# ScalarE asks for a set of activation functions only where another or an unknown one is held

## The chip, the cores and the metric

The kernel runs on one core of one Trainium2 chip. The metric is the device time of one execution in microseconds (us); less is better. In the profile, PE is TensorE (PEld its weight loads), DVE is VectorE, ACT is ScalarE, POOL is GpSimd, and SP is SyncE, which issues most of the transfers.

## What is computed

The input is x, 8 x 512 x 128 in fp32: 4096 tokens of 128 features. Twelve blocks follow each other, four layers of (half a feed-forward block, a mixer, half the feed-forward block again), each on the layer-normed x and added back to it:

```python
for layer in range(4):
    x = x + 0.5 * ffn[layer](layernorm(x))
    x = x + mixer[layer](layernorm(x))
    x = x + 0.5 * ffn[layer](layernorm(x))
```

- ffn 0: 16 gated experts with SiLU (top 2 by sigmoid scores) and a shared one; ffn 1: 12 experts, top 2, with exact GELU, and a shared one; ffn 2: 8 experts, top 2, SiLU, and a shared one; ffn 3: ReLU with two low-rank additions.
- mixer 0: a gated state-space scan (SiLU, softplus, 16 decays exp(-a dt)); mixer 1: sums over time of cosines and sines, weighted with an exponential, an RMS norm and a SiLU gate; mixer 2: linear attention; mixer 3: a running softmax-like scan (exp, ln), sigmoid gates, then a squared-ReLU block.

So nearly every block needs ScalarE functions of two kinds: exp and ln (the layer norm alone takes 1/sqrt as exp(-0.5 ln v)), and one of SiLU, sine, GELU or sigmoid. These are kept in different **sets**; an ACT_TABLE_LOAD on ACT makes one of them the active one. Square, copy, abs, identity and ReLU are in each of them.

## The kernel before, in words

x lies in SBUF with the features on the partitions. The tokens are eight chunks of 512 columns, and each block goes over the eight chunks. The five engines each run their own written list of instructions, and order between them is kept by semaphores (`wait_ge`). An engine never passes over an instruction that waits. The program has three parts:

- **Old stages 0 to 2** (`OLD`): ffn 0 (`ffn`, by `stage_loop` a loop of seven chunks and one written out; each of its nine jobs for a chunk has one SiLU on ACT, L1199), mixer 0 (`mix_stage` with `front0` and `back0`: step c runs the front of chunk c + 1 merged with the back of chunk c; a loop of three pairs of steps, the rest written out), ffn 0 again. While ffn 0 works on a chunk, the norm and the routing of the next one (`prologue`) are spread between its jobs.
- **The middle** (`middle`), all written out from the list `MIDDLE_PARTS`, in five rounds. A round is a step over the eight chunks in which several parts are merged: `combine` and mixer 1 (`front1`, `back1`) in the second round, `combine` and mixer 2 (`mix2`) in the fourth, and in rounds one to four the norm and the routing of the sparse ffn (`route_a`, `route_b`), whose shared expert takes one GELU or SiLU for each half (L1349). After each routing come the tiles of the experts (`tile_part`: ht, gu, tr), 73 or 71 of 128 tokens. The tiles use a single set throughout.
- **Old stages 9 to 11**: ffn 3 (ReLU, four jobs for each chunk), mixer 3 (`mix_stage` with `front3`, `middle3` and `back3`, so three chunks are in work at once), ffn 3 again.

ACT asks for its sets in two ways. Where the functions are exp, ln, or SiLU and sine, the text has a request by hand ahead of them, each time and whatever is held, for example in `norm_rstd`, the second half of every layer norm:

```python
nc.scalar.preload_act_table_set(NORM_SET)                                        # L1165
act.wait_ge(p.sem, p.value(c, f"var{n}"))
run(dst, PS[:, bank, :], ACT.Ln, bias=eps).then_inc(a.mark(f"lnv{n}"), 1)        # L1167
act.wait_ge(a.sem, a.value(c, f"lnv{n}"))
run(dst, dst, ACT.Exp, scale=-0.5).then_inc(a.mark(f"rstd{n}"), 1)               # L1169
```

For SiLU in ffn 0 and in the shared experts and tiles, GELU and sigmoid there is none, and the compiler sets a load directly before the activation that needs one, under the activation's own line (L1199, L1209, L1226, L1349, L1369). A request by hand is always a load in the program.

Lines that matter below: L1160 the square of the norm, L1285 to L1289 abs, sine and cosine of mixer 1 (`sin0` to `sin3`), L1296 its squares, L1271 and L1274 its gate (SiLU, exp), L1301 to L1305 its RMS norm, L1343 the exp of the routing weights, L1245 and L1252 the decays of mixer 0, L1418 to L1423 and L1412 to L1415 the exps of mixer 3 (`ab`, `eab`, `e12`), L1435 the squares of its squared ReLU, L1209 every copy out of PSUM, the sigmoids too. The names that stand in the rows for SBUF (MT, WB, vb, hid) are shared by the tiles of several parts.

Of the kernel before, what the change touches and what calls it, by code (L numbers as in the profile page):

```python
# [42 lines left out]
NORM_SET = "natural_log_exp_and_others"  # L43
SILU_SET = "silu_and_others"


# [288 lines left out]
def build(nc, x_in, small_in, w0_in, w1_in, w2_in, w3_in, sel_in, idx_in, b1_in, out, hs_d, y_d, bias_d):  # L335
    ctx = ExitStack()
    with ctx:
# [199 lines left out]

        def stage_loop(eng, s, layer, body):

            with eng.Fori(0, B - 1) as c:  # L540
                body(c, (s, c + 1))
            body(B - 1, None)

        def mix_stage(eng, layer, front, back, middle=None):
# [12 lines left out]
            for c in range(-last, 0):  # L557
                step(c, c % 2)
            pairs = (B - last) // 2
            with eng.Fori(0, pairs) as two:  # L560
                step(two * 2, 0)
                step(two * 2 + 1, 1)
            for c in range(2 * pairs, B):
                step(c, c % 2)
# [588 lines left out]
        def _(act):  # L1153
            run = nc.scalar.activation
            eps = epsc[:, 0:1]

            def norm_square(steps, c, n="", bank=A_BANK, dst=sq[:, :]):
# [4 lines left out]
            def norm_rstd(steps, c, n="", bank=B_BANK, dst=sq[:, :]):  # L1162

                p, a, d = steps
                nc.scalar.preload_act_table_set(NORM_SET)  # L1165
                act.wait_ge(p.sem, p.value(c, f"var{n}"))
                run(dst, PS[:, bank, :], ACT.Ln, bias=eps).then_inc(a.mark(f"lnv{n}"), 1)  # L1167
                act.wait_ge(a.sem, a.value(c, f"lnv{n}"))
                run(dst, dst, ACT.Exp, scale=-0.5).then_inc(a.mark(f"rstd{n}"), 1)  # L1169

            def prologue(s, c, part):
                kind, layer = STAGES[s]
                steps = prologues[s]
                p, a, d = steps
                if part == "square":
                    norm_square(steps, c)
                if part == "rstd":
                    norm_rstd(steps, c)
                if part == "gexp" and layer == 0:
                    nc.scalar.preload_act_table_set(NORM_SET)  # L1180
                    e = EXPERTS[layer]
                    act.wait_ge(d.sem, d.value(c, "ltok"))
                    run(tk[:, 12, :, 0:e], ltok_view(layer)[:, :, e:2 * e], ACT.Exp, scale=-1.0)\
                        .then_inc(a.mark("gexp"), 1)

            def ffn(s, layer):
                J = JOBS[layer]
                func = {0: ACT.Silu, 3: ACT.Relu}[layer]
                for part in pro_parts(layer):
                    prologue(s, 0, part)  # L1190

                def body(c, pro):
# [10 lines left out]
                stage_loop(act, s, layer, body)  # L1203

# [12 lines left out]
            def front0(c, part, odd):  # L1217
                p, a, d = mixes[0]
                norm0_parts(0, c, part)
                if part == "xz_copy":  # L1220
                    copy_of(c, mixes[0], "xc", P_BANK, M0["XC"][:, 1:T + 1], "xcp")
                    nc.scalar.preload_act_table_set(SILU_SET)
                    copy_of(c, mixes[0], "z", Q_BANK, pair(0, 6, odd), "sz", ACT.Silu)
                if part == "xs":
                    act.wait_ge(d.sem, d.value(c, "c2"))
                    run(pair(0, 4, odd), TF, ACT.Silu).then_inc(a.mark("xs"), 1)  # L1226
                if part == "xd_copy":
                    copy_of(c, mixes[0], "xd", N_BANK, M0["xd"], "xds")
                if part == "soft":
                    nc.scalar.preload_act_table_set(NORM_SET)  # L1230

                    copy_of(c, mixes[0], "dtpre", V_BANK, M0["v"], "v", ACT.Identity, bias=smallc("a0_bdt"))
                    act.wait_ge(a.sem, a.value(c, "v"))
                    run(M0["av"], M0["v"], ACT.Abs).then_inc(a.mark("av"), 1)
                    act.wait_ge(a.sem, a.value(c, "av"))
                    run(TF, M0["av"], ACT.Exp, scale=-1.0).then_inc(a.mark("ev"), 1)
                    act.wait_ge(a.sem, a.value(c, "ev"))
                    run(M0["av"], TF, ACT.Ln, bias=epsc[:, 3:4]).then_inc(a.mark("lv"), 1)
                    copy_of(c, mixes[0], "C", P_BANK, pair(0, 8, odd), "Cs")

            def back0(c, part, odd):
                p, a, d = backs[0]
                fd = mixes[0][2]
                if part.startswith("decay"):
                    nc.scalar.preload_act_table_set(NORM_SET)  # L1245
                    if part == "decay0":
# [10 lines left out]
            def front1(f, c, part):  # L1257
# [11 lines left out]
                if part == "gate":  # L1269
                    after(d, c, "g3")  # L1270
                    nc.scalar.preload_act_table_set(SILU_SET)  # L1271
                    run(sg, sg, ACT.Silu).then_inc(a.mark("sg"), 1)
                    after(d, c, "cl1")
                    nc.scalar.preload_act_table_set(NORM_SET)  # L1274
                    run(M1T["p"], M1T["p"], ACT.Exp).then_inc(a.mark("p"), 1)

            def back1(f, c, part):
                p, a, d = back1_steps
                if part[:-1] == "sin":
# [4 lines left out]
                    after(d, c, f"r{m}")  # L1284
                    nc.scalar.preload_act_table_set(SILU_SET)  # L1285
                    run(cos, r, ACT.Abs).then_inc(a.mark(f"abs{m}"), 1)
# [13 lines left out]
                if part == "rs":  # L1300
                    nc.scalar.preload_act_table_set(NORM_SET)  # L1301
                    after(d, c, "t")
# [35 lines left out]
            def route_b(f, c, part):  # L1338
                n, layer = f * B + c, FFNS[f]
                p, a, d = routeB_steps  # L1340
                if part == "gexp":
                    after(d, n, "diff")
                    nc.scalar.preload_act_table_set(NORM_SET)  # L1343
# [13 lines left out]
            def tile_part(f, t, part):  # L1357
# [7 lines left out]
                if part == "gu":  # L1365
                    after(on["g"], g, "g")
                    if g > 1:
                        after(on["hid"], g - 2, "hid")
# [25 lines left out]
            def front3(c, part, odd):  # L1394
# [7 lines left out]
                if part == "kv_copy":  # L1402
                    copy_of(c, mixes[3], "k", P_BANK, pair(3, 7, odd), "ks")
                    copy_of(c, mixes[3], "v", Q_BANK, pair(3, 9, odd), "vs")
                if part == "r_copy":
                    copy_of(c, mixes[3], "r", R_BANK, pair(3, 11, odd), "sr", ACT.Sigmoid)

            def middle3(c, part, odd):
                p, a, d = middles

                def exps(*which):
                    nc.scalar.preload_act_table_set(NORM_SET)  # L1412
                    for name, made, t in which:
# [3 lines left out]
                if part == "ab":  # L1417
                    nc.scalar.preload_act_table_set(NORM_SET)  # L1418
                    act.wait_ge(d.sem, d.value(c, "db"))
                    run(AB, AB, ACT.Exp).then_inc(a.mark("ab"), 1)  # L1420
# [8 lines left out]
            def back3(c, part, odd):  # L1429
# [17 lines left out]
                if part == "rc_gate":  # L1447
                    copy_of(c, backs[3], "rc", S_BANK + 1, M3["rcs"], "src", ACT.Sigmoid)

# [5 lines left out]
            p, a, d = prep  # L1455
            nc.scalar.preload_act_table_set(NORM_SET)
            run(sv[:, 0:NS], small("a0_alog"), ACT.Exp).then_inc(a.mark("ealog"), 1)
# [11 lines left out]
            for s in OLD:  # L1469
# [5 lines left out]
                else:  # L1475
                    act.wait_ge(x_ready, s * B + X0)
                    mix_stage(act, layer, *((front0, back0) if layer == 0 else (front3, back3, middle3)))

# [988 lines left out]
```

## Time and profile before

| | |
|---|---|
| median of 3 runs | 3363.25 us (3360.75 to 3364.12) |
| the profiled execution: its own time | 3363.08 us |
| its span, first to last instruction | 3361.3 us |
| PE, DVE, ACT, POOL busy | 2656.3, 1877.0, 1663.7, 549.3 us |
| mean granted clock of TensorE | 0.882 of full speed |

The busy time of an engine is a sum over its instructions; it doesn't tell whether anything waited for them. A row of the timeline is one instruction (or a few alike): its start, how long it took, engine, line, operation, what it writes and reads, and in brackets how long the engine stood idle before it and what ended that. The chain of waits is followed back from the last instruction; it reaches back to 655 us of the span and ends there, so the first stages are read from the timeline.

### The profile page before, as it was taken

Reading aid. Unit: us, or ns where it says so; the run is one execution under the profiler, and the core shown is the slowest. Engines: PE = TensorE matmul, PEld = TensorE weight load, DVE = VectorE, ACT = ScalarE, POOL = GpSimd, SP = SyncE. Lnnn points to the kernel's source line nnn. Section 1 sums busy time; section 2 is a strip of 40 time slices with the busy share of each in tenths; the row PEclk is TensorE's granted clock in tenths of the full one; section 3 lists DMA queues with packets and bytes.
Section 4 is the critical chain, followed back from the end, with each engine's and each line's share of the span. In section 5 each row is a group of like instructions: output and inputs, shape, how many; then the busy total and the mean of one; then the engine's idle time right before and its main releaser. Section 6 shows DMA issues by size and latency. Waiting matters only on the chain.

```text
span 3361.3 us, 38759 instructions
## 1 busy us (share of the span) xinstructions
PE 2656.3 (79%) x9027; PEld 1378.3 (41%) x9058; DVE 1877.0 (56%) x4151; ACT 1663.7 (49%) x2616; POOL 549.3 (16%) x553
## 2 busy tenths in 40 slices
PE   6998767699986996677767987699776997856569
PEld 2443222244442774233325764377443774312223
DVE  5675888766634334788863324333234333577746
ACT  3444666444354443676753435344353442377643
POOL 0000000000024331012133323433023340000000
PEclk9998888799987997888878989799687999877779
DMA  9100000000001111000021121111111111000000
GB/s 402 78 0 0 0 0 0 0 0 0 0 21 34 49 49 39 6 20 18 8 78 44 49 73 53 37 53 46 43 33 35 53 49 50 0 0 0 0 3 22
DMA packets 82631, 121.85 MB, mean 36 GB/s; under 512 B 16045, under 2 KB 69833, under 8 KB 80292
## 3 DMA queue, kind: packets, MB, share of 16 engines
q1 hardware_dynamic: 64932, 85.76, 7.8%
q0 software_dynamic: 17536, 34.13, 3.0%
q8 instruction: 76, 1.25, 0.1%
q14 instruction: 87, 0.71, 0.1%
HBM read 57.68 MB, written 64.50 MB: 36 GB/s over the span
## 4 chain that ended last, share of the span: by engine, by line
PE 47%; DVE 13%; ACT 12%; issue 5%; DMA 2%; POOL 1%; SPq 0%; DVEq 0%; ACTq 0%; POOLq 0%
PE PS L1019 12%; PE PS L1038 6%; PE PS L1027 3%; PE PS L717 3%; ACT L1165 3%; PE PS L725 2%; DVE MT L1691 2%; PE PS L733 2%; PE PS L966 2%; PE PS L1005 2%; PE PS L955 2%; DVE WB L1700 1%; POOL hs_scratch L1494 1%; DVE MT L1847 1%; ACT sq L1167 1%
## 5 line engine op out<-in xcount | busy, mean ns | idle before, releaser
L1494 POOL DMA_INDIRECT hs_scratch<-rows,posi x256 | 261.9, 1023 | 1698.7 <-DVE tcol L1904 1031.7
L2058 DVE TENSOR_TENSOR hm<-ge,PS 128x384 f32<-128x384 f32 (+1 forms) x292 | 157.1, 538 | 399.6 <-ACT ge L1369 326.8
L1501 POOL DMA_INDIRECT y_scratch<-yv,yi x292 | 283.7, 971 | 526.1 <-DVE yi L2069 516.9
L1199 ACT ACTIVATE actb<-PS,SM 128x512 f32<-128x512 f32 x144 | 98.9, 687 | 259.2 <-PE PS L717 202.5
L1019 PE MATMUL PS<-WA,hT 128*128 x600 | 223.9, 496 | 1.2 <-ACT hT L1364 1.0
L1374 ACT ACTIVATE hmT<-PS 128x384 f32<-128x384 f32 x292 | 143.1, 490 | 139.5 <-PE PS L1027 139.5
L1019 PE MATMUL PS<-WB,hT 128*128 x568 | 209.2, 492 | 2.2 <-ACT hT L1364 0.8
L1369 ACT ACTIVATE ge<-PS 128x384 f32<-128x384 f32 (+1 forms) x292 | 139.3, 477 | 132.2 <-PE PS L1019 131.9
L1364 ACT ACTIVATE hT<-PS 128x128 f32<-128x128 f32 x292 | 80.9, 277 | 223.7 <-PE PS L1005 223.7
L2067 DVE TENSOR_SCALAR yv<-PS,got 128x128 f32<-128x128 f32 x292 | 102.4, 351 | 146.2 <-PE PS L1043 83.4
L796 PE MATMUL PS<-MT,SM 128*128 128x512 f32 x256 | 149.0, 666 | 28.5 <-DVE MT L1755 27.8
L1005 PE MATMUL PS<-SM,got 128*128 128x128 f32 x292 | 90.0, 308 | 84.7 <-DMA got<-hs_scratch 84.7
L717 PE MATMUL PS<-H,WB 128*128 (+1 forms) x288 | 152.1, 610 | 5.2 <-DVE GB L1621 3.3
L1662 DVE SCALAR_TENSOR_TENSOR vb<-PS,SM,actb 128x512 f32<-128x512 f32 x128 | 96.0, 750 | 92.6 <-PE PS L725 75.2
L725 PE MATMUL PS<-H,WB 128*128 (+1 forms) x288 | 147.1, 592 | 0.0
L1027 PEld LDWEIGHTS PS<-SM,hm 128*128 128x128 f32 (+1 forms) x876 | 112.0, 139 | 84.1 <-issue 49.5
L1165 ACT ACT_TABLE_LOAD x112 | 143.7, 1283 | 1.9
L1027 PE MATMUL PS<-SM,hm 128*128 128x128 f32 (+1 forms) x876 | 143.5, 273 | 0.0
L733 PE MATMUL PS<-hid,WB 128*128 128x512 f32 x288 | 141.9, 592 | 0.0
L1019 PEld LDWEIGHTS PS<-WA,hT 128*128 128x128 f32 x600 | 112.2, 207 | 44.2 <-issue 5.4
L1038 PE MATMUL PS<-WA,hmT 128*128 x900 | 125.6, 276 | 0.7 <-DVE yi L2069 0.5
L1019 PEld LDWEIGHTS PS<-WB,hT 128*128 128x128 f32 x568 | 98.2, 193 | 56.1 <-issue 18.6
(381 smaller groups left out, 5550.5 us busy)
## 6 DMA issues: line engine op xcount, KB each, us to landing
hs_scratch<-WA SPq DMA_DIRECT2D x12, 2112.0 KB, 41.4
got<-hs_scratch SPq DMA_DIRECT2D x292, 66.0 KB, 1.8
back<-y_scratch SPq DMA_DIRECT2D x32, 512.0 KB, 4.0
WA<-in_w SPq DMA_DIRECT2D x1, 7296.0 KB, 21.0
WB<-in_w SPq DMA_DIRECT2D x1, 4736.0 KB, 15.0
y_scratch<-yv,yi POOLq DMA_INDIRECT x292, 2.2
hs_scratch<-rows,posi POOLq DMA_INDIRECT x256, 2.3
bias<-bias_scratch SPq DMA_DIRECT2D x150, 0.8 KB
```

Source lines behind the costliest of these rows:

```text
L717: mm(PS[:, G_BANK + j % 2, :], wg[:, j * P:(j + 1) * P], h, start=True, stop=True)\
L725: mm(PS[:, U_BANK + j % 2, :], wu[:, j * P:(j + 1) * P], h, start=True, stop=True)\
L733: mm(PS[:, Y_BANK, :], wd[:, jj * P:(jj + 1) * P], hid[:, jj % HID, :], start=jj == 0, stop=jj == J - 1 and layer > 1).then_inc(y_added, 1)
L796: mm(PS[:, R_BANK, :], small("ident"), STATES[n % 4], start=n == 0, stop=n == NS - 1)\
L1005: nc.tensor.transpose(PS[:, TH_BANK, 0:P], got[:, slot, 0:P], small("ident")).then_inc(on["th"].mark("th"), 1)
L1019: last = mm(out, hT[:, odd, :], w[:, bass.ds(e * (2 * fw) + k * fw, fw)], start=True, stop=True)
L1027: last = nc.tensor.transpose(PS[0:n, TR_BANK, k * P:(k + 1) * P], hm[:, odd, k * P:k * P + n], small("ident"))
L1038: last = mm(out, hmT[0:n, odd, k * P:(k + 1) * P], w[0:n, bass.ds(e * (3 * P) + (WAT[layer]["down"] + k * P), P)], start=k == 0, stop=laye ...
L1165: nc.scalar.preload_act_table_set(NORM_SET)
L1494: pool.indirect_dma_start(hs_d[:, :], bass.IndirectOffsetOnAxis(ap=posi[:, c % 2, t, k:k + 1], axis=0), rows[:, c % 2, k, t, :], None).the ...
L1501: pool.indirect_dma_start(y_d[:, :], bass.IndirectOffsetOnAxis(ap=yi[:, g % SENT:g % SENT + 1], axis=0), yv[:, g % SENT, :], None, bounds_ ...
L2058: v.tensor_tensor(hm[:, odd, 0:fw], ge[:, odd, 0:fw], PS[:, 2 + odd, 0:fw], ALU.mult)\
```

## The change

ACT's text keeps a note, `held`, of the set it asked for last. `use_set(name)` asks only if another one is noted; `forget()` clears the note where a loop begins and where it ends, since the text of a loop's body stands once for all its rounds. All requests by hand go through it, and the activations that had none get one (`SILU_SET`, `GELU_SET`, `SIGMOID_SET`), so the compiler adds none of its own.

```diff
+        def stage_loop(eng, s, layer, body, forget=lambda: None):
             with eng.Fori(0, B - 1) as c:
+                forget()
                 body(c, (s, c + 1))
+            forget()
             body(B - 1, None)
...
+            held = [None]
+            def use_set(name):
+                if held[0] != name:
+                    act.preload_act_table_set(name)
+                    held[0] = name
+            def forget():
+                held[0] = None
...
-                nc.scalar.preload_act_table_set(NORM_SET)
+                use_set(NORM_SET)
                 act.wait_ge(p.sem, p.value(c, f"var{n}"))
...
                     for j in range(J):
+                        if layer == 0:
+                            use_set(SILU_SET)
                         act.wait_ge(hid_ready, n0 + (j - behind(j, J, 2) + 1 + CREDIT))
                         act.wait_ge(g_ready, n0 + (j + 1))
...
                     kw = {"bias": smallc("bg1", j)} if layer == 1 else {}
+                    use_set(GELU_SET if layer == 1 else SILU_SET)
                     after(p, n, f"g{j}")
...
                 if part == "rc_gate":
+                    use_set(SIGMOID_SET)
                     copy_of(c, backs[3], "rc", S_BANK + 1, M3["rcs"], "src", ACT.Sigmoid)
```

`mix_stage` gets the same two calls of `forget` around its loop. The other requests (the gates and sines of mixer 1, the decays, the routing's exp, mixer 3's exps, SiLU in `front0`, the tiles' GELU or SiLU, the other sigmoid) change in the same way. Nothing else in the program changes, and the other four engines' lists stay as they are.

On ACT, in mixer 3's loop (`middle3`, `back3`): before, from the last square of the squared ReLU to the first sigmoid.

```order
L1435 ACTIVATE H<-hid 128x512
L1412 ACT_TABLE_LOAD
L1414 REGISTER_ALU
L1415 ACTIVATE MT<-MT 128x512
L1414 REGISTER_ALU
L1415 ACTIVATE MT<-MT 128x512
L1208 REGISTER_ALU
L1209 ACT_TABLE_LOAD
L1209 ACTIVATE hid<-PS 128x512
```

The change, the same stretch.

```order
L1457 ACTIVATE H<-hid 128x512
L1436 REGISTER_ALU
L1437 ACTIVATE MT<-MT 128x512
L1436 REGISTER_ALU
L1437 ACTIVATE MT<-MT 128x512
L1167 ACT_TABLE_LOAD
L1226 REGISTER_ALU
L1227 ACTIVATE hid<-PS 128x512
```

Every load is now under the line of `use_set`, L1167. The one ahead of the two exps is gone, and the one for the sigmoid stands ahead of the register instruction of its wait.

On ACT, at the end of a chunk of mixer 1 in the middle: before, its last squares, the gate, the RMS norm and the shared expert's GELU.

```order
L1296 ACTIVATE MT<-MT 128x512 x2
L1271 ACT_TABLE_LOAD
L1272 ACTIVATE WB<-WB 128x512
L1274 ACT_TABLE_LOAD
L1275 ACTIVATE WB<-WB 128x512
L1301 ACT_TABLE_LOAD
L1303 ACTIVATE MT<-MT 128x512
L1305 ACTIVATE MT<-MT 128x512
L1349 ACT_TABLE_LOAD
L1349 ACTIVATE actb<-PS,SM 128x512
```

The change, the same stretch.

```order
L1315 ACTIVATE MT<-MT 128x512 x2
L1291 ACTIVATE WB<-WB 128x512
L1167 ACT_TABLE_LOAD
L1294 ACTIVATE WB<-WB 128x512
L1322 ACTIVATE MT<-MT 128x512
L1324 ACTIVATE MT<-MT 128x512
L1167 ACT_TABLE_LOAD
L1369 ACTIVATE actb<-PS,SM 128x512
```

The gate's SiLU finds the sines' set held and the RMS norm the gate's exp; two of four loads are left out.

On ACT, in ffn 0's loop: before, the routing's exp of the next chunk between two jobs.

```order
L1180 ACT_TABLE_LOAD
L1182 ISA
L1183 ACTIVATE tk<-LT 128x64
L1196 REGISTER_ALU
L1199 ACT_TABLE_LOAD
L1199 ACTIVATE actb<-PS,SM 128x512
```

The change, the same stretch.

```order
L1167 ACT_TABLE_LOAD
L1198 ISA
L1199 ACTIVATE tk<-LT 128x64
L1167 ACT_TABLE_LOAD
L1214 REGISTER_ALU
L1217 ACTIVATE actb<-PS,SM 128x512
```

Both loads stay; the second now stands ahead of the waits of the job that follows.

## Rows read from the trace of the kernel before

**Rows 1.** The page: span, busy time by engine.

```profile
span 3361.3 us, 38759 instructions
...
PE 2656.3 (79%) x9027; PEld 1378.3 (41%) x9058; DVE 1877.0 (56%) x4151; ACT 1663.7 (49%) x2616; POOL 549.3 (16%) x553
```

**Rows 2.** ACT's groups by line: busy us, mean ns, idle before and its releasers.

```profile
L1165 ACT ACT_TABLE_LOAD x112 | 143.7, 1283 | 1.9
...
L1199 ACT ACT_TABLE_LOAD x42 | 53.9, 1283 | 21.8 <-DVE hid L1662 14.2 <-PE PS L717 7.3
...
L1456 ACT ACT_TABLE_LOAD x1 | 1.3, 1283 | 11.0 <-DMA SEL<-in_sel 11.0
```

**Rows 3.** Busy time by stretch; after the engines: PE clock, DMA share, GB/s.

```profile
37.00:288.00 251.00, 240.92 (x604) 101.17 (x612) 165.40 (x362) 108.27 (x134) 0.00 (x0) 1.00 0.24 104
288.00:655.00 367.00, 255.93 (x503) 89.56 (x510) 309.69 (x384) 222.14 (x287) 0.00 (x0) 0.83 0.00 0
2451.00:2458.00 7.00, 6.83 (x28) 4.05 (x29) 3.56 (x16) 1.79 (x3) 5.32 (x6) 1.00 0.40 123
```

**Rows 4.** Timeline of ACT in the first mix stage: start us, us, what, idle before.

```profile
431.83 1.28 ACT L1245 ACT_TABLE_LOAD   x1
...
440.55 1.95 ACT L1252 ACTIVATE MT<-WB,sv 128x512 f32<-128x512 f32 x3 [7.43 <-DVE actb L1691]
```

**Rows 5.** Timeline, one chunk of the second middle round, the sines.

```profile
1542.86 1.23 DVE L1847 TENSOR_TENSOR_SCAN MT<-ones,MT 128x512 f32<-128x512 f32 x1
...
1544.01 1.14 ACT L1296 ACTIVATE MT<-MT 128x512 f32<-128x512 f32 x2
```

**Rows 6.** Timeline, the same chunk's end.

```profile
1576.39 0.69 DVE L1691 TENSOR_TENSOR MT<-PS,MT 128x512 f32<-128x512 f32 x1
...
1577.68 1.28 ACT L1301 ACT_TABLE_LOAD   x1
...
1580.30 0.69 DVE L1691 TENSOR_TENSOR MT<-MT,WB 128x512 f32<-128x512 f32 x1 [3.22 <-ACT MT L1305]
```

**Rows 7.** Timeline, one chunk of the fourth middle round.

```profile
2461.11 0.63 ACT L1169 ACTIVATE sq<-sq 128x512 f32<-128x512 f32 x1
...
2461.75 1.28 ACT L1165 ACT_TABLE_LOAD   x1
...
2462.51 1.16 PE L884 MATMUL PS<-SM,hs 128*128 128x128 f32 x8 [2.36 <-DVE hs L1521]
...
2464.30 0.58 ACT L1209 ACTIVATE MT<-PS 128x512 f32<-128x512 f32 x1
```

**Rows 8.** Timeline, one chunk of the last mix stage.

```profile
3046.73 1.28 ACT L1165 ACT_TABLE_LOAD   x1
...
3049.39 1.28 ACT L1165 ACT_TABLE_LOAD   x1
3049.40 0.69 DVE L1691 TENSOR_TENSOR vb<-PS,vb 128x512 f32<-128x512 f32 x1 [1.44 <-ACT vb L1169]
...
3052.06 0.69 DVE L1521 TENSOR_TENSOR WB<-PS,sq 128x512 f32<-128x512 f32 x1 [0.66 <-ACT sq L1169]
...
3055.61 3.78 PE L1093 MATMUL PS<-WB,WA 128*128 128x512 f32 x4 [0.73 <-DVE WB L1700]
...
3059.18 1.92 PE L1076 MATMUL PS<-sq,SM 128*128 128x512 f32 x2
...
3060.70 1.28 ACT L1165 ACT_TABLE_LOAD   x1
...
3065.65 1.28 ACT L1412 ACT_TABLE_LOAD   x1
...
3068.22 0.69 DVE L1691 TENSOR_TENSOR MT<-MT,AA 128x512 f32<-128x512 f32 x1 [0.73 <-ACT MT L1415]
```

**Rows 9.** The chain of waits, first and last of its 49 removed loads.

```profile
1338.79 1.28 ACT L1285
...
3211.70 1.28 ACT L1412
```

More of the change, by code:

```diff
@@ L44 @@
 SILU_SET = "silu_and_others"
+GELU_SET = "gelu_and_others"
+SIGMOID_SET = "sigmoid_and_others"
 def tiles_of(layer):
@@ L536, in sent_by, with mix_stage @@
             return 16 * ((last - slot + SENT - 1) // SENT)
-        def stage_loop(eng, s, layer, body):
+        def stage_loop(eng, s, layer, body, forget=lambda: None):
             with eng.Fori(0, B - 1) as c:
+                forget()
                 body(c, (s, c + 1))
+            forget()
             body(B - 1, None)
-        def mix_stage(eng, layer, front, back, middle=None):
+        def mix_stage(eng, layer, front, back, middle=None, forget=lambda: None):
             runs = [(back, BACK[layer])] + ([(middle, MIDDLE[layer])] if middle else []) + [(front, FRONT[layer])]
@@ L560, in mix_stage @@
             with eng.Fori(0, pairs) as two:
+                forget()
                 step(two * 2, 0)
                 step(two * 2 + 1, 1)
+            forget()
             for c in range(2 * pairs, B):
@@ L1179, in prologue @@
                 if part == "gexp" and layer == 0:
-                    nc.scalar.preload_act_table_set(NORM_SET)
+                    use_set(NORM_SET)
                     e = EXPERTS[layer]
@@ L1201, in body @@
                             prologue(*pro, part)
-                stage_loop(act, s, layer, body)
+                stage_loop(act, s, layer, body, forget)
             def copy_of(c, steps, product, bank, dst, name, func=ACT.Copy, src=None, **kw):
@@ L1221, in front0 @@
                     copy_of(c, mixes[0], "xc", P_BANK, M0["XC"][:, 1:T + 1], "xcp")
-                    nc.scalar.preload_act_table_set(SILU_SET)
+                    use_set(SILU_SET)
                     copy_of(c, mixes[0], "z", Q_BANK, pair(0, 6, odd), "sz", ACT.Silu)
                 if part == "xs":
+                    use_set(SILU_SET)
                     act.wait_ge(d.sem, d.value(c, "c2"))
@@ L1229, in front0 @@
                 if part == "soft":
-                    nc.scalar.preload_act_table_set(NORM_SET)
+                    use_set(NORM_SET)
                     copy_of(c, mixes[0], "dtpre", V_BANK, M0["v"], "v", ACT.Identity, bias=smallc("a0_bdt"))
@@ L1244, in back0 @@
                 if part.startswith("decay"):
-                    nc.scalar.preload_act_table_set(NORM_SET)
+                    use_set(NORM_SET)
                     if part == "decay0":
@@ L1270, in front1 @@
                     after(d, c, "g3")
-                    nc.scalar.preload_act_table_set(SILU_SET)
+                    use_set(SILU_SET)
                     run(sg, sg, ACT.Silu).then_inc(a.mark("sg"), 1)
                     after(d, c, "cl1")
-                    nc.scalar.preload_act_table_set(NORM_SET)
+                    use_set(NORM_SET)
                     run(M1T["p"], M1T["p"], ACT.Exp).then_inc(a.mark("p"), 1)
@@ L1284, in back1 @@
                     after(d, c, f"r{m}")
-                    nc.scalar.preload_act_table_set(SILU_SET)
+                    use_set(SILU_SET)
                     run(cos, r, ACT.Abs).then_inc(a.mark(f"abs{m}"), 1)
@@ L1300, in back1 @@
                 if part == "rs":
-                    nc.scalar.preload_act_table_set(NORM_SET)
+                    use_set(NORM_SET)
                     after(d, c, "t")
@@ L1342, in route_b @@
                     after(d, n, "diff")
-                    nc.scalar.preload_act_table_set(NORM_SET)
+                    use_set(NORM_SET)
                     run(tcol[:, 5, :], tcol[:, 4, :], ACT.Exp).then_inc(a.mark("gexp"), 1)
@@ L1366, in tile_part @@
                     after(on["g"], g, "g")
+                    use_set(GELU_SET if layer == 1 else SILU_SET)
                     if g > 1:
@@ L1411, in exps @@
                 def exps(*which):
-                    nc.scalar.preload_act_table_set(NORM_SET)
+                    use_set(NORM_SET)
                     for name, made, t in which:
@@ L1417, in middle3 @@
                 if part == "ab":
-                    nc.scalar.preload_act_table_set(NORM_SET)
+                    use_set(NORM_SET)
                     act.wait_ge(d.sem, d.value(c, "db"))
@@ L1447, in back3 @@
                 if part == "rc_gate":
+                    use_set(SIGMOID_SET)
                     copy_of(c, backs[3], "rc", S_BANK + 1, M3["rcs"], "src", ACT.Sigmoid)
@@ L1455, in _ @@
             p, a, d = prep
-            nc.scalar.preload_act_table_set(NORM_SET)
+            use_set(NORM_SET)
             run(sv[:, 0:NS], small("a0_alog"), ACT.Exp).then_inc(a.mark("ealog"), 1)
@@ L1476, in _ @@
                     act.wait_ge(x_ready, s * B + X0)
-                    mix_stage(act, layer, *((front0, back0) if layer == 0 else (front3, back3, middle3)))
+                    mix_stage(act, layer, *((front0, back0, None) if layer == 0 else (front3, back3, middle3)), forget)
         @block.gpsimd
```

## The prediction

> **What bounds the kernel now.** I read the page first [rows 1]: PE is busy for 2656.3 us of 3361.3, ACT for 1663.7. So no removal on ACT counts by itself; it counts where PE or DVE stands and waits for ACT. Next, ACT's groups [rows 2]: a table load takes 1283 ns in every group, the 112 of the norm (L1165) alone 143.7 us. There are eighteen groups of loads, from that one down to the single L1456, and their counts add up to 390, or 500 us. Third, stretches [rows 3], and last the timeline of one chunk for each part, with the chain of waits beside it, to see which load had a waiter.
>
> In ffn 0 PE is busy for 240.92 of 251 us, so ACT has slack. In the first mix stage DVE is busy for 309.69 of 367. In the second and fourth middle rounds and in the last mix stage the chain runs through DVE, ACT and PE in turn: there a load can be on the path.
>
> **What is removed.** I matched each load of before with the change's list, with the loops unrolled. 129 go and 2 are added (ahead of the last chunk in both ffn 0 stages), 263 stay. So ACT loses 127 x 1.283 = 163 us of work. By part: 4 around ffn 0's starts, 28 in the first mix stage, 7, 30, 7 and 15 in the four middle rounds, 38 in the last mix stage. The chain of waits holds 14 of the second round, 8 of the fourth and 27 of the last mix stage, 49 in all and 57.9 us [rows 9]; after 655 us, where the chain begins, no other removed load is on it. That is the ceiling from the chain, because behind each load another waiter may be late.
>
> **The last mix stage**, 38 loads. A full chunk loses five, of which [rows 8] have the four that someone waits for:
> - 3046.73 and 3049.39 stand ahead of two norms for which DVE waits, 1.44 us at 3049.40 and 0.66 at 3052.06. Without them the first norm ends at 3048.08, just behind DVE's scan, so 1.30 of the 1.44 comes back; the second ends 2.56 earlier, which takes away 0.64 of the 0.66. Together 1.94.
> - 3060.70: its Ln starts at 3061.98; late next is the product L1076, which ends at 3059.18 + 1.92 = 3061.10 and moves along with the 1.94. So 0.85 comes back, not 1.28.
> - 3065.65: the exps behind it hold DVE up by 0.73 at 3068.22; 0.70 comes back.
> - The fifth (L1412 ahead of the first two exps) lies in time in which ACT waits for DVE anyway: nothing.
>
> Together 3.49 of 6.4 us, and the chain has six such chunks: 20.9. The partial steps at both ends have one load with a waiter, then two, each worth its 1.28: 3.8. Sum 24.8.
>
> **The second middle round**, 30 loads. At a chunk's end [rows 6] DVE has made L1303's input by 1576.39 + 0.69 = 1577.08, so the Ln could follow the exp at once, and DVE's wait of 3.22 shrinks by the load's 1.28. That is so in five of the eight chunks (in two others DVE is later, in the last the load stays): 5 x 1.3 = 6.5. The gate's load ahead of it only moves ACT to where DVE is later. The load between the first two sines also goes, in seven chunks, but the second square of [rows 5] needs the scan that ends at 1542.86 + 1.23 = 1544.09. It would end at about 1544.70 instead of 1545.15: 7 x 0.5 = 3.5. The routing's exp (L1343): not on the chain, 0. Sum 10.
>
> **The fourth round**, 15 loads. The load at 2461.75 stands between two norms [rows 7]. Without it ACT's copy would not start 1.28 earlier: its product L884 ends at 2462.51 + 1.16 = 2463.67, against 2464.30 now. So 0.6 in each of six chunks, and 1.5 in the first, which loses two: 5.0.
>
> **Everything else: 0.** First mix stage: DVE covers it; the decays' load lies in an idle time of 7.43 us [rows 4]. If that cover were gone the bound would be 28 x 1.28 = 36. First and third rounds: none of their 14 is on the chain. ffn 0: the loads at L1199 no longer wait before they start; they stood idle for 7.3 us on PE's account [rows 2], at most that comes back, and PE's 240.92 of 251 hides it. The two added loads lie in ACT's wait for the next chunk. Nothing is added on another queue, and no new wait is made.
>
> **Sum.** 24.8 + 10 + 5.0 = 39.8. The profiled execution took 3363.08 us, 0.2 under the median of the runs, so about **3323 us**. A measurement of this kernel can tell some 0.2% (7 us) from no change.
>
> **A rule against the row.** A removed load shows no pause around itself: the Exp before ends at 2461.11 + 0.63 = 2461.74, the load starts at 2461.75 [rows 7]. The Trainium skill, page ScalarE: Activation LUTs, section What ACT_TABLE_LOAD costs, gives 1283 ns for the load, as the rows do, and a drain of about 1380 ns more for every switch to a different set. If each load on the path brought that too, the sum would be 2.07 times mine, an estimate of 82 us by that page. But it speaks of a different set, while the removed loads ask for the one that is held. The rows show that such a load costs its full 1.28 too, and no drain, so I stay with 1.28.
>
> **The rivals.**
> - **The clock takes part of it back.** Six of the last stage's chunks and the fourth round's chunks each have the same pattern of clock; work that is shifted by half a microsecond can fall into the lower level. Then the fourth round gives nothing and the second little: 3363.1 - 24.8 = 3338, and 3345 if the last mix stage loses a quarter as well. Against it: what moves is ACT's and DVE's more than PE's.
> - **More comes back.** L1093 takes 3.78 us and L1076 1.92 [rows 8], both at 1.2 GHz, after PE stood idle. Shorter waits may leave it at 2.4 GHz: up to 1.9 + 0.9 = 2.8 us in each of six chunks, 17 us: 3306. The chain's whole 57.9 gives 3305. On this side, too, stands the Trainium skill, page TensorE: Matmul & The Clock Gate, Part 1: by default the clock is throttled and activity releases it. No row here shows a denser mix stage.
> - **Slower.** In the fourth round PE runs from 2451 to 2458 at a clock of 1.00, busy for 6.83 us of 7 [rows 3]. If the shifted phase put that stretch at 1.2 GHz, each chunk would take 6.8 us longer, eight 55, and the result is 3363.1 - 39.8 + 55 = 3378. It decides from six chunks on, where 41 us outweigh the gain. Against it: PE's idle time ahead of that stretch isn't made longer.
> - **It doesn't do what it says.** If a removed load cost nothing because its set was held, or the compiler put it back, the time would stay at 3363. The rows have 1283 ns for held sets as well, and the change's list has no second kind of load.
>
> **How the numbers follow.** My forecast, all terms within about 8 us: 0.52. Part given back (3333 to 3347): 0.20. More (3303 to 3314): 0.21. Nothing, within 0.2%: 0.03. Slower: 0.04. The range of 8 in 10 leaves out the last two, the far end of the first rival and of the second: **3302 to 3344**. Faster by over 0.2%: 0.93; within 0.2%: 0.03; slower: 0.04.
>
> **What would show it.** Loads 263 instead of 390 in the groups, ACT busy for about 1501 us. In the last mix stage each full step shorter by 3.5 us and DVE's waits of 1.44 and 0.73 nearly gone; the second round's DVE wait of 3.22 down to about 1.9; the fourth round's step shorter by 0.6; ffn 0, first mix stage, rounds one and three and all tiles as long as before. The prediction is wrong if the first mix stage moves by more than 3 us, if the waits go but the steps keep their length (then the clock or a later waiter took it), or if a load that stays takes other than 1.28 us.

## The result, and the profile after

The changed kernel takes **3317.0 us** (median of 3 runs, 3313.9 to 3317.8) against 3363.25 before: a ratio of 0.9857, interval 0.9842 to 0.9871, or 46 us. The forecast was 3323 in a range of 3302 to 3344. A second set of runs of the change (e11 below) gave 3315.7 and 0.9867 (0.985 to 0.9883).

From the page of the changed kernel: the span, busy time by engine, the chain of waits by engine, and ACT's group of table loads (busy us, mean ns, idle before).

```profile
span 3315.2 us, 38643 instructions
...
PE 2652.3 (80%) x9027; PEld 1373.1 (41%) x9058; DVE 1874.5 (57%) x4151; ACT 1492.9 (45%) x2489; POOL 549.1 (17%) x553
...
PE 48%; DVE 16%; ACT 8%; issue 5%; DMA 2%; POOL 1%; SPq 0%; DVEq 0%; ACTq 0%; POOLq 0%
...
L1167 ACT ACT_TABLE_LOAD x263 | 337.4, 1283 | 78.7 <-DVE WB L1723 40.1
```

Beside [rows 1, 2]: PE and DVE do what they did (2652.3 and 1874.5 us busy), and ACT has lost 170.8 us. There are 263 loads, all under the line of `use_set`, and one takes 1283 ns as before. The 127 loads that went are 163 us. The other 8 us are a first thing that the forecast didn't have: most activations that follow each other at once overlap by 0.09 or 0.10 us, and a load between them prevents it. So the rows that follow show loads worth up to 1.4 us, not 1.28.

Where the 46 us came from is best seen stage by stage. I took the starts of the stages from ACT's timelines of all the kernels and subtracted. A stage starts with its first norm square; the two mix stages and what follows the last one start with the norm's first Ln, the tiles with the first copy of `ht`, and the first ffn 0 with its first SiLU; the last stage ends with its last activation. The columns stand for one profiled execution each, in us:

| stage | before | after | change again (e11) | e1: nothing removed | forecast of the difference | difference |
|---|---|---|---|---|---|---|
| ffn 0, twice | 520.8 | 520.9 | 521.4 | 521.5 | 0 | 0 |
| first mix stage | 366.3 | 364.5 | 363.6 | 368.2 | 0 | -1.8 |
| rounds one and three | 316.7 | 316.9 | 316.0 | 317.3 | 0 | 0 |
| **second round** | 472.6 | 458.35 | 458.45 | 472.4 | -10 | **-14.25** |
| **fourth round** | 228.1 | 225.1 | 225.2 | 225.2 | -5 | **-3.0** |
| tiles, four times | 866.5 | 867.5 | 867.6 | 866.0 | 0 | +1.0 |
| ffn 3, twice | 214.5 | 214.45 | 215.2 | 215.1 | 0 | 0 |
| **last mix stage** | 328.9 | 300.6 | 299.6 | 326.8 | -24.8 | **-28.4** |

One step of the last mix stage in the changed kernel, which answers to [rows 8]; its first norm square starts at 3016.73, where that of [rows 8] starts at 3043.74, so two rows are compared after 27.01 is taken off those of before.

```profile
3016.73 0.60 ACT L1176 ACTIVATE vb<-PS 128x512 f32<-128x512 f32 x1 [5.32 <-PE PS L1105]
3017.34 1.28 ACT L1167 ACT_TABLE_LOAD   x1
...
3018.64 1.06 ACT L1442 ACTIVATE WB<-WB 128x1024 f32<-128x1024 f32 x1
...
3019.60 0.67 ACT L1183 ACTIVATE vb<-PS,epsc 128x512 f32<-128x512 f32 x1
...
3020.96 0.69 DVE L1714 TENSOR_TENSOR vb<-PS,vb 128x512 f32<-128x512 f32 x1
...
3022.88 0.68 DVE L1544 TENSOR_TENSOR WB<-PS,sq 128x512 f32<-128x512 f32 x1
...
3025.39 1.15 ACT L1437 ACTIVATE MT<-MT 128x512 f32<-128x512 f32 x2 [2.23 <-DVE MT L1718]
...
3026.40 3.78 PE L1099 MATMUL PS<-WB,WA 128*128 128x512 f32 x4 [1.66 <-DVE WB L1723]
...
3029.98 1.92 PE L1082 MATMUL PS<-sq,SM 128*128 128x512 f32 x2
...
3031.93 0.69 ACT L1183 ACTIVATE sq<-PS,epsc 128x512 f32<-128x512 f32 x1 [0.45 <-PE PS L1082]
...
3033.31 0.69 DVE L1714 TENSOR_TENSOR fin<-PS,sq 128x512 f32<-128x512 f32 x1 [3.00 <-ACT sq L1185]
...
3035.48 1.13 ACT L1437 ACTIVATE MT<-MT 128x512 f32<-128x512 f32 x2
...
3037.34 0.69 DVE L1714 TENSOR_TENSOR MT<-MT,AA 128x512 f32<-128x512 f32 x1
```

The load that stays (3017.34) is the one after the sigmoids. The Ln at 3019.60 starts before the exp of 3018.64 ends at 3019.70: that is the overlap. DVE's product with the first norm (3020.96) and with the second (3022.88) have no wait any more; [rows 8] had 1.44 and 0.66. Relative to the step's start they come 1.43 and 2.17 us earlier, the Ln of 3031.93 3.05 (against 3.8 for three loads, since it now waits 0.45 for PE's L1082), and DVE's product of 3037.34 3.87, with its wait of 0.73 gone. The next step starts 33.68 us after this one, against 37.54 before. DVE's long wait at 3033.31 is 3.00 us, where it was 3.86. PE's L1099 still takes 3.78 us here and L1082 1.92.

Not every step is like this one. All six full steps of before are 37.54 to 37.60 us long, with L1076 at 1.91. In the change two are 33.68 long, with L1082 (the same product) at 1.91; the other four are 33.05, 33.18, 32.82 and 33.25 long, and L1082 takes 1.02, 1.54, 1.02 and 1.42 in them. In the first and the fifth step:

```profile
2963.72 1.02 PE L1082 MATMUL PS<-sq,SM 128*128 128x512 f32 x2
...
3097.08 1.02 PE L1082 MATMUL PS<-sq,SM 128*128 128x512 f32 x2
```

The granted clock is 1.00 (2.4 GHz) during these two and 0.50 (1.2 GHz) during that of 3029.98. e2 and e11 below repeat the six lengths to within 0.02 us.

### The profile page after: what moved, and what is told of

Same layout as the page of the kernel before. It is cut to its first block, busy times and chain, and to the rows that moved or that the text cites. A ratio compares the mean times of both kernels' runs of the same rounds, so it can differ in the third digit from the quotient of the medians.

```text
span 3315.2 us, 38643 instructions
## 1 busy us (share of the span) xinstructions
PE 2652.3 (80%) x9027; PEld 1373.1 (41%) x9058; DVE 1874.5 (57%) x4151; ACT 1492.9 (45%) x2489; POOL 549.1 (17%) x553
## 4 chain that ended last, share of the span: by engine, by line
PE 48%; DVE 16%; ACT 8%; issue 5%; DMA 2%; POOL 1%; SPq 0%; DVEq 0%; ACTq 0%; POOLq 0%
PE PS L1025 12%; PE PS L1044 6%; PE PS L1033 3%; PE PS L723 3%; ACT L1167 3%; DVE MT L1714 2%; PE PS L731 2%; PE PS L739 2%; PE PS L972 2%; DVE WB L1723 2%; PE PS L961 2%; PE PS L1011 2%; DVE MT L1870 1%; POOL hs_scratch L1517 1%; PE PS L1099 1%
## 5 line engine op out<-in xcount | busy, mean ns | idle before, releaser
L1167 ACT ACT_TABLE_LOAD x263 | 337.4, 1283 | 78.7 <-DVE WB L1723 40.1
L802 PE MATMUL PS<-MT,SM 128*128 128x512 f32 x256 | 150.5, 672 | 28.5 <-DVE MT L1778 27.8
```

The source lines that it names most:

```text
L802: mm(PS[:, R_BANK, :], small("ident"), STATES[n % 4], start=n == 0, stop=n == NS - 1)\
L1167: act.preload_act_table_set(name)
```

## The experiments

First set: the loads put back, all parts but one. In e1 every request that stood in the old text is emitted again, whatever is held, and only the compiler's former loads are requests ahead of the waits; e2 to e4 and e8 free one part each.

```diff
+            FREE = ()              # e2 ("mix3",)  e3 ("mix1",)  e4 ("mix0",)  e8 ("mix2", "route")
-            def use_set(name):
+            def use_set(name, part=None):
-                if held[0] != name:
+                if held[0] != name or (part is not None and part not in FREE):
```

**e1, only the place changed** (392 loads).

> All requests of before stay (none is dropped because its set is held); only the requests that the compiler used to place itself (SiLU in ffn 0, GELU, sigmoid) are written ahead of the waits, as in the change. Theory (what counts are the dropped loads that had a waiter): same time as before, ratio 1.000 within 0.001, every part as long as before within 1 us. Rival (the earlier place of the written requests brings part of the gain): ffn 0 or the mix stages shorter, 3345 to 3358 us.

Measured: 3362.2 us, ratio 1.0004 (0.9994 to 1.0014). Asking ahead of the wait rather than behind it is worth nothing at the places where this change does it. Its last mix stage is 326.8 long and its fourth round 225.2, where before has 328.9 and 228.1: with the same loads in it, either stage can differ by 2 to 3 us. In the last mix stage 1.5 of the 2.1 us arise in two steps in which the product L1105 (L1099 before) takes 1.51 and 1.13 us instead of 2.07.

**e2, only mixer 3's requests free** (354 loads).

> Held sets are respected only in mixer 3 (38 loads fewer than e1). Theory: the whole 28 us that the last mix stage lost in the change come back here and nowhere else, 3335 us. Rival (the clock's phase gave a part of it, since the earlier parts had shifted): the stage loses only the 25 us that the path gives, or fewer, 3338 to 3345.

Measured: 3335.5 us, 0.9923 (0.9907 to 0.994); last mix stage 299.5, 27.3 under e1's. All of the change's gain in this stage comes from its 38 loads.

**e3, only mixer 1's requests free** (369 loads, 23 fewer than e1).

> Held sets are respected only in mixer 1's front and back, in the second middle round (23 loads fewer). Theory: 10 us of path time, the 14.3 measured in the change being 10 and the two chunks whose PE stretch happened to run at 1.2 GHz in the profile of before: 3349 to 3353 and a stage of 462 us give or take 4. Rival (the path time is 14): a stage of 458 us here too, and 472.6 in e1, e2 and e4, each within 1 us.

Measured: 3351.7 us, 0.9972 (0.9963 to 0.9982); second round 458.4, 14.0 under e1's, as in the whole change: the rival of the expectation, not its theory. The total is only 10 us down: the same execution lost 2.5 us in the fourth round (227.8 against e1's 225.2), where its loads are e1's.

**e4, only mixer 0's requests free** (364 loads).

> Held sets are respected only in mixer 0 (28 loads fewer, the most after mixer 3 and round two). Theory: DVE covers ACT there, so 0 to 2 us of 36 come back: 3361 to 3364 and a stage of 364.5 to 366.5 us. Rival (loads count in proportion to their number): 28 x 1.28 = 36 us, 3327.

Measured: 3359.0 us, 0.9993 (0.9983 to 1.0003), stage 365.2 against 368.2. Not to be told from no change by the total.

**e8, only the routing's and mixer 2's requests free** (356 loads).

> Held sets are respected only in mixer 2 and in the routing of the sparse ffns (36 loads fewer than e1: 15 of round four, 7 each of rounds one to three). Theory (0.6 us of path time in each chunk of the fourth round): that round 5 us shorter than the 225 to 228 us that it takes without the change, 220 to 223; the other rounds as before; 3355 to 3358. Rival (the clock takes it back): a stage of 225 as in the change, 3359 to 3362, ratio 1.000 within 0.001.

Measured: 3361.0 us, 0.9995 (0.9986 to 1.0004). The fourth round is 221.9, the shortest of all kernels and 3.2 below the change's own, with the same loads in it; the total is that of the rival. The timelines of the two run in step to within 0.25 us from the third chunk on; the 3.2 arise in the first two, in which PE is busy for 32.35 of 42 us in the change, at a mean granted clock of 0.58. The same two products of the round's first chunk, in the changed kernel:

```profile
2348.49 2.07 PE L848 MATMUL PS<-sq,SM 128*128 128x512 f32 x2 [0.69 <-ACT sq L1176]
...
2360.13 2.07 PE L909 MATMUL PS<-hs,MT 128*128 128x512 f32 x2 [0.37 <-ACT MT L1227]
```

and in e8:

```profile
2365.25 1.13 PE L848 MATMUL PS<-sq,SM 128*128 128x512 f32 x2 [0.69 <-ACT sq L1182]
...
2375.35 2.08 PE L909 MATMUL PS<-hs,MT 128*128 128x512 f32 x2 [0.37 <-ACT MT L1233]
```

L848 takes 2.07 us in the one and 1.13 in the other; L909, 2.07 and 2.08, is at the slower pace in both. In the second chunk L909 takes 2.06 in the change and 1.10 in e8. In windows of 17 to 20 us over those two chunks the granted clock is 0.59 and 0.58 in the changed kernel, 0.66 and 0.72 in e8. The loads in this round are the same in both, so the difference is one of the clock; what sets it, no run isolates.

**e5, a second load behind each of mixer 3's requests** (e1 with 48 more, 440 loads; between the two stands a wait for constants that is long satisfied).

```diff
+                if part == "mix3":
+                    act.wait_ge(consts, 6)
+                    act.preload_act_table_set(name)
```

> e1 with every request by hand of mixer 3 doubled: behind each of its 48 loads there is a second one. Theory (a load costs its 1.28 us in full where ACT is late, and the slack that swallowed part of the removed ones is used up): five of the six added loads of a full chunk are on the path, about 6.4 us in each of six chunks and 6 at the ends, a stage of 370 us (368 to 375), 3400 to 3408. Rival (a load of a held set is cheap in itself, or the loads' cost is shared out as in the removal, 4 us of 6.4): 350 to 358 in the stage, 3385 to 3392.

Measured: 3410.9 us, 1.0141 (1.0125 to 1.0156); last mix stage 377.1, 50.3 over e1's. A full step goes from 37.55 us (the distance of two reciprocals on DVE) to 44.00. It has six such requests, and five times 1.283 is 6.42: five lie on the path, and the sixth, ahead of the first two exps, shows next to nothing: ACT waited 0.65 us for DVE there in e1, and nobody waits for the rest. So a load more costs its full price where ACT is waited for and no slack is left, while the five that the change removes from a step bring 3.9, because the next waiter is late behind each.

Second set: one load for each chunk put back into the change.

**e11, the change again**, as the control of the next two.

> The change as it is, beside the two kernels of this call that put one load for each chunk back. Theory: 3317, the fourth round within 221.9 and 225.2 us, the last mix stage 300.6 within 0.5. Rival (the fourth round and the first mix stage scatter from run to run by up to 3 us and the change's total with them): the two stages differ from the first run of the change by over 1 us with the same program.

Measured: 3315.7 us. Second, fourth round and last mix stage as in its first profile (458.45, 225.2, 299.6); the first mix stage 363.6.

**e9, a load ahead of the first two exps of each step of mixer 3**, and **e10, ahead of the last two**.

```diff
                 def exps(*which):
+                    if which[0][0] == "ea":      # e10: "e1"
+                        forget()
                     use_set(NORM_SET)
```

> The change, with one load put back in each of mixer 3's eight middle steps: ahead of the first two exps (the former L1412 of 3052.66), for which the prediction took nothing. In the change's trace ACT now waits 2.23 us there for VectorE, and the load needs 1.28. Theory (only the slack at the place counts): last mix stage 300.6 within 0.5, total 3317. Rival (a load on ACT costs its time and the lost overlap wherever it stands): +11 us, 3328.

> The change, with one load put back in each of mixer 3's eight middle steps: ahead of the last two exps of a step (the former load of 3065.65). In the change's trace those exps end at 3036.61 and VectorE comes to their result at 3037.34, so 0.7 of the load's 1.28 + 0.1 has cover there, and behind the exps stand a load and the sigmoids, which are late by the whole 1.4. Theory (the first waiter decides, 0.7 for each chunk, as the prediction took it from the other side): +5 to +6 us, last mix stage 306. Rival (the sigmoids behind are waited for too): +11, 312. Rival 2 (slack again, nothing): 300.6.

Measured, e9: 3318.7 us, last mix stage 299.59 against the control's 299.61: eight loads, nothing. ACT's timeline of e9 shows the load in the wait that was 2.23 us long without it:

```profile
3024.83 1.28 ACT L1167 ACT_TABLE_LOAD   x1
3027.04 1.15 ACT L1439 ACTIVATE MT<-MT 128x512 f32<-128x512 f32 x2 [0.93 <-DVE MT L1720]
```

e10: 3325.9 us, last mix stage 306.5: +6.9 against the control, where +5 to +6 was expected. The full steps are longer by 0.82, 0.77, 0.25, 0.26, 1.19 and 0.87 us: L1082 takes 1.02 to 1.49 in all of them, while in the control two have 1.91. DVE's wait of [rows 8] (0.73, before `MT<-MT,AA`) is back, to the hundredth:

```profile
3041.66 1.28 ACT L1167 ACT_TABLE_LOAD   x1
...
3042.96 1.15 ACT L1439 ACTIVATE MT<-MT 128x512 f32<-128x512 f32 x2
...
3044.23 0.69 DVE L1716 TENSOR_TENSOR MT<-MT,AA 128x512 f32<-128x512 f32 x1 [0.73 <-ACT MT L1439]
```

The term "0.70 comes back" was of the right kind and size (0.69 on the mean of the six), and slack at the place of a load is what decides. In the totals e9 stands 3 us and e10 10 us above the control; each holds 3 us that arose elsewhere, though up to the last mix stage the two are the same program as the control. In e9 they are in the second round, 461.9 us long instead of 458.45. One chunk's four products L877 take 3.76 us there, and DVE waits 3.46 for them:

```profile
1563.66 3.76 PE L877 MATMUL PS<-MT,SM 128*128 128x512 f32 x4
...
1567.53 0.69 DVE L1716 TENSOR_TENSOR MT<-PS,MT 128x512 f32<-128x512 f32 x1 [3.46 <-PE PS L877]
```

The stretch around them (window, then busy time of PE, PEld, DVE, ACT, POOL, then the granted clock), in e9 and below it in the changed kernel:

```profile
1563.00:1567.00 4.00, 4.00 (x8) 1.82 (x8) 1.07 (x2) 1.91 (x2) 0.00 (x0) 0.50 0.00 0
```

```profile
1563.00:1567.00 4.00, 2.12 (x7) 0.81 (x6) 2.84 (x5) 2.40 (x3) 0.00 (x0) 1.00 0.00 0
```

PE is busy for all of 4 us at 0.50, which is 1.2 GHz, in the one, and for 2.12 of them at 1.00, 2.4 GHz, in the other.

Third set: can more be had?

**e6, the change with six more requests moved ahead of the waits** (both of mixer 1's gate, the sines, the routing's exp, the tiles' GELU or SiLU, the last norm of mixer 3; 263 loads). For instance:

```diff
+                    use_set(SILU_SET)
                     after(d, c, "g3")
-                    use_set(SILU_SET)
```

> The change, and in seven places the request is written ahead of the wait that stood before it (mixer 1's gate and sines, the routing's exp, the tiles' GELU or SiLU, and for mixer 3's exps ahead of the square of the third norm): the same 263 loads. Theory (a load under a wait is free): the gate's load no longer follows the clip, 0.5 us in each of eight chunks of round two, 0.2 in each of mixer 3, some 6 us in all, 3309 to 3313. Rival (these waits were hidden anyway): 3314 to 3318 as the change.

Measured: 3312.7 us (3307.3 to 3323.4), 0.9856 (0.9836 to 0.9876). The total can't be told from the change; some 6 us were expected. In the profiles the second round is 455.5 (-2.8), the last mix stage 299.8, within its scatter.

**e7, e6 and ffn 3's loop without `forget`** (248 loads; its ReLU, copies and squares are in each set, so nothing changes the set in that loop).

```diff
-                stage_loop(act, s, layer, body, forget)
+                stage_loop(act, s, layer, body, *([forget] if layer == 0 else []))
```

> e6, and the loops of ffn 3 no longer forget: 16 loads fewer. Theory: PE covers ACT there (101.43 us busy of 112), the norm's Ln starts 0.2 us earlier and nobody waits: as e6 within 2 us. Rival (the norms of ffn 3 are on the path, as the chain has seven or eight of their loads in each stage): 0.2 to 1.3 us in each of 14 chunks, 3 to 16 us under e6.

Measured: **3303.8 us** (3301.7 to 3305.9), 0.9825 (0.9812 to 0.9839), the best of all: 9 us under e6, for 15 loads. In the profiles 8 of them are in ffn 3, which goes from 112.5 to 107.2 us, and its second pass from 101.1 to 98.4; the last mix stage from 299.8 to 298.3. The expectation that PE covers ffn 3's loads was wrong, though PE is busy there for 102.32 of 112 us (before, from 2810 to 2922). One chunk of ffn 3 before (which still has the load, as the change does), then in e7, where it is 12.26 us long instead of 12.88:

```profile
2862.00 1.28 ACT L1165 ACT_TABLE_LOAD   x1
2862.24 0.75 DVE L1651 TENSOR_SCALAR vb<-PS,SM 128x512 f32<-128x512 f32 x1 [1.04 <-PE PS L725]
...
2863.29 0.69 ACT L1167 ACTIVATE sq<-PS,epsc 128x512 f32<-128x512 f32 x1
...
2864.84 0.69 DVE L1521 TENSOR_TENSOR H<-PS,sq 128x512 f32 x1 [1.06 <-ACT sq L1169]
```

```profile
2839.06 0.60 ACT L1217 ACTIVATE actb<-PS 128x512 f32<-128x512 f32 x1 [1.98 <-PE PS L723]
2839.56 0.68 ACT L1183 ACTIVATE sq<-PS,epsc 128x512 f32<-128x512 f32 x1
...
2841.38 0.68 DVE L1545 TENSOR_TENSOR H<-PS,sq 128x512 f32 x1
...
2841.64 0.60 ACT L1217 ACTIVATE actb<-PS 128x512 f32<-128x512 f32 x1 [0.74 <-PE PS L723]
```

With the load DVE stands 1.06 us for the norm's exp, and the next chunk's product is that much later; without it the Ln follows the copy at once, DVE finds the norm done, and ACT in its turn waits 0.74 for PE. So of the 1.28, 0.62 comes back: one late input per chunk, and the engine that is "always busy" waits for it.

## Why the prediction was right, point by point

- **What a load costs.** "A table load takes 1283 ns in every group", whether its set is held or not: shown by the page after (263 at 1283 ns) and by e5 (6.45 us for five on the path). That it costs no more was nearly right: a load between two activations also takes away their overlap, 0.1 us. The load at 3017.34 is a switch, from the sigmoid's set to that of the norm. It starts 0.01 us behind the square that ends at 3017.33, and the exp follows 0.02 after its end, so even a switch costs 1.283 us and no pause. The Trainium skill, page ScalarE: Activation LUTs, section What ACT_TABLE_LOAD costs, adds a drain of about 1380 ns to every such switch; this trace doesn't agree, and the measurement decides.
- **Last mix stage, 24.8 forecast, 28.4 measured** (27.3 in e2 against e1). The terms of a full step were 1.94, 0.85 and 0.70, sum 3.49. Measured in the step shown: 2.17 by the second norm, 0.88 more by the third Ln, 0.82 more by the exps, sum 3.87. The order of waiters was as told, and "the fifth: nothing" was shown by e9. Each term was 0.03 to 0.23 too small, mostly by the lost overlap. The six full steps together went from 225.3 to 199.7 us, by 25.6 where 20.9 was forecast: 6 x 3.87 is 23.2, and the rest is the product L1082, faster in four of the six. So the rival "more comes back" was right here for its 0.9 a chunk of L1076, in part (2.4 us), and wrong for the 1.9 of L1093. The two ends gave 2.7, not 3.8.
- **Second round, 10 forecast, 14.25 measured** (14.0 in e3): the term of the sum that was most off. Seven chunks gained, in the difference of e3's and e1's timelines at the RMS norm's exp, 1.7, 1.8, 2.0, 3.3, 1.9, 2.0 and 1.5, together 14.2. Of these the stretches from the gate's exp to the RMS norm's exp hold 10.75 (1.42, 1.05, 1.42, 3.00, 1.42, 1.42, 1.02), and all else 3.46. So "7 x 0.5 = 3.5" was right: in the chunk of [rows 5] the second square now waits for DVE's scan, and what follows comes 0.47 us earlier.

```profile
1533.35 0.63 ACT L1315 ACTIVATE MT<-MT 128x512 f32<-128x512 f32 x1 [0.79 <-DVE MT L1870]
```

"5 x 1.3 = 6.5" was right for its five chunks too (6.7). Wrong was the nothing for "two others", the fourth and the seventh, which gained 3.00 and 1.02. Before, their Ln waited for DVE, and DVE for four products; the fourth chunk:

```profile
1522.54 3.76 PE L871 MATMUL PS<-MT,SM 128*128 128x512 f32 x4
...
1527.13 0.63 ACT L1303 ACTIVATE MT<-MT 128x512 f32<-128x512 f32 x1 [1.60 <-DVE MT L1691]
```

I took that wait as fixed, but it hangs on the clock, which was 0.50 during these products. In the change the same products take 1.96 us in both chunks, and ACT doesn't wait there. Of the fourth chunk's 3.00 the load gives 1.4 and the faster products 1.6; the 1.02 of the seventh is the load's alone, since e1 has its products at 1.96 already. In e9, where another chunk had its 3.76, the round's gain was 10.7.

The timeline of the changed kernel, first the product of that fourth chunk, then the end of the fifth, which answers to [rows 6]:

```profile
1513.19 1.96 PE L877 MATMUL PS<-MT,SM 128*128 128x512 f32 x4
...
1565.88 0.63 ACT L1294 ACTIVATE WB<-WB 128x512 f32<-128x512 f32 x1
1566.42 0.61 ACT L1322 ACTIVATE MT<-MT 128x512 f32<-128x512 f32 x1
...
1567.72 0.69 DVE L1714 TENSOR_TENSOR MT<-MT,WB 128x512 f32<-128x512 f32 x1 [1.81 <-ACT MT L1324]
```

The RMS norm's first activation (L1322) follows the gate's exp at once, and DVE's wait is 1.81; the forecast, from 3.22, was 1.9.

- **Fourth round, 5.0 forecast, 3.0 measured**, and not all of the 3.0 is the loads': against e1 the change gives nothing (225.1 and 225.2), and e8, with these loads gone, 3.3. With the loads kept the round took 224.9 to 228.1 in six profiles, without them 221.9 to 227.2 in seven; the means, 226.0 and 224.8, are 1.2 apart, less than the scatter. What "0.6 in each of six chunks" had wrong can be read in the chunk of [rows 7], whose fin square starts 18.04 us earlier in the changed kernel:

```profile
2444.48 1.75 PE L890 MATMUL PS<-SM,hs 128*128 128x128 f32 x8 [2.36 <-DVE hs L1544]
...
2446.27 0.60 ACT L1227 ACTIVATE MT<-PS 128x512 f32<-128x512 f32 x1 [1.33 <-PE PS L890]
...
2449.73 2.86 PE L972 MATMUL PS<-hid,WB 128*128 128x512 f32 x4
```

ACT's copy waits for PE as forecast, but its product takes 1.75 us at a granted clock of 0.61 where it took 1.16 at 1.00, so that the copy comes no earlier (2446.27 + 18.04 = 2464.31, before 2464.30). L972 in turn takes 2.86, where before the same product (L966) took 3.27. The chunk is 23.62 us long instead of 24.00. In the seventh chunk L890 takes 1.16 and the copy does come 0.6 earlier, but L972 takes 3.55 against 3.16. From the third to the sixth a chunk is 0.3 to 0.5 us shorter than before, not 0.6: the clock took part back, as the first rival had it. e2 and e5 have chunks of 23.62 and 23.64 with the loads kept; L890 is slow in them (1.96 and 1.7), so the load costs little or nothing there.
- **Everything else, 0 forecast.** Right for ffn 0, rounds one and three, and the tiles; not quite for the first mix stage. The windows after, for ffn 0, the first mix stage and the stretch of the slower rival, answering to [rows 3]:

```profile
37.00:288.00 251.00, 240.89 (x604) 101.19 (x612) 165.48 (x362) 109.56 (x135) 0.00 (x0) 1.00 0.24 103
288.00:655.00 367.00, 258.12 (x504) 87.63 (x512) 309.11 (x384) 184.70 (x259) 0.00 (x0) 0.84 0.00 0
2433.00:2440.00 7.00, 6.87 (x28) 4.09 (x29) 3.54 (x15) 1.79 (x3) 5.35 (x6) 1.00 0.38 123
```

DVE covers the first mix stage, but not wholly: with its 28 loads kept the stage took 366.3 to 368.6 (six profiles), without them 363.6 to 366.1 (seven), the means 2.4 us apart. That is under the 3 us that I had named as the point where the forecast fails, but it isn't nothing. I had looked at the decays' load alone. The norm's load did have a waiter: DVE stood 0.45 to 1.30 us for the norm's exp in each chunk from the second on, before:

```profile
447.47 1.28 ACT L1165 ACT_TABLE_LOAD   x1
...
450.15 0.69 DVE L1521 TENSOR_TENSOR hs<-PS,sq 128x512 f32<-128x512 f32 x1 [0.46 <-ACT sq L1169]
```

In the change it doesn't wait in any of them:

```profile
450.76 0.67 DVE L1544 TENSOR_TENSOR hs<-PS,sq 128x512 f32<-128x512 f32 x1
```

Part of that comes back as a wait for PE: DVE's waits for L796 (L802 in the change) grow from 11.8 to 15.8 us. A regular chunk takes 44.09 us in the change; before, two took 43.7 and the others 44.55 to 44.66.

- **The sum.** Means over all profiles with a stage's loads against all without, e5, e7 and e10 left out in the last mix stage, and e6 and e7 in the second round: 328.2 - 299.8 = 28.4, 472.5 - 459.1 = 13.4, 1.2 and 2.4, together 45.4 of the 46 us. The total came within 6 us of the forecast partly by luck: three terms were too small and the fourth round's too large.
- **The rivals.** "The clock takes part back" did not come in the total, but it did in the fourth round, and e9 shows what one chunk can cost, 3.4 us. "More comes back" came in the second round in one chunk (1.6 us) and in four steps of the last mix stage (2.4), not at its 17. "Slower": the fourth round's dense stretch kept its clock of 1.00, with PE busy for 6.87 of 7 us (the window from 2433, which answers to that from 2451). "It doesn't do what it says" fell by the 263 loads and e1.
- ACT was forecast at 1501 us busy and is at 1492.9, because of the overlap again.

## What to carry over

Count a removed instruction not by its length but by the wait behind it, one after the other: of 6.4 us in a step 3.9 came back, and where the engine waited anyway, nothing (e9). The reverse isn't symmetric: what is added on the path costs its full length where no slack is left (e5), and less where some is (e10). And a stage in which PE is busy nearly all the time may still hold one late input per chunk: look for the row with the wait before a removal is costed at nothing (e7 found 8 us in two stages that my expectation had at zero, and the norm's load of the first mix stage was of the same kind). Last, a wait that hangs on slow products is not a fixed thing: it can go when the phase shifts, as in the fourth chunk of the second round, and it can come.

## What the runs showed of the hardware

- A request for the set that is held costs 1283 ns, like one for another, and keeps the activations on either side from overlapping by 0.09 or 0.10 us. Hence ACT's 170.8 us for 127 loads, 1.34 each, where their own time is 163.
- The same four products take 1.96 or 3.76 us, with a granted clock of 1.00 or 0.50 around them, and it isn't the program alone that decides. Up to the last mix stage e9, e10, e11 and the change are the same program; their first mix stages took 363.6, 365.9, 363.6 and 364.5 us, their second rounds 461.9, 458.6, 458.45 and 458.35, their fourth rounds 224.2, 227.2, 225.2 and 225.1. In the second round e9 and the change run in step to 0.02 us for the first 120 us and then get different clocks. So single stages move by 1 to 3.5 us on their own, more than two of the terms of the sum. A total of this kernel doesn't settle a term of 3 us; a stage's length in several kernels does so better, and the length of one regular chunk better still.
